# Queries turned two batches per step ahead of time, and three small pieces of work moved between engines

## The chip, the cores and the metric

The kernel runs on one core of one Trainium2 chip. The metric is the device time of one execution in microseconds (us), the median of several runs. Engines are named as the profile names them: PE is TensorE's matmul and PEld its weight load, DVE is VectorE, ACT is ScalarE, POOL is GpSimd, SP is SyncE, which only issues DMAs here.

## The reference, cut to what matters

The input `x` has 32 batches of 128 rows by 256 features, all float32. Each batch attends with 16 heads of width 16 to its own 128 context rows, and every row then goes through the feed-forward network of one of 8 experts.

```python
x = x + attention(layernorm(x), ctx, ctx) @ w_proj.T + b_proj     # 16 heads, softmax over 128
n = layernorm(x)
e = argmax(n @ Wr.T + br)                                         # one expert per row
h = relu(n @ W1[e].T + b1[e])                                     # 256 -> 1024
x = x + h @ W2[e].T + b2[e]                                       # 1024 -> 256
```

## The kernel before

One loop of numbered steps, from -7 to 54, is written out for each engine; each engine executes its own list in order, and semaphores tie the lists together. `s.has(lag)` says that batch `s.number - lag` is due at this stage in this step. With n the number of the step, the stages of attention are:

- The queries of batch n+3 are turned: `first_stats` or its three parts on DVE (mean and variance, L975, L996, L1005; step n+6's batch), an inverse root and a shift on POOL (L455, L436), the layer norm on ACT into `q_pad` (L512), four transposes on PE (`turn_queries`, L706), a copy to `q_t` on ACT (L533).
- The scores of batch n+2 go into `bank_s`, which is half of PSUM (L816, drawn by `pairings`, L594); DVE takes their row maximum (L1101) and PE turns it (L704); DVE adds it to the queries (L1086).
- Batch n: PE computes the scores again, transposed and with the maximum taken off (L771); ACT takes the exponential (L522) into `p_t`.
- Batch n-1: weighed sum (L738), copy on ACT (L508), transposes back, reciprocal and product on DVE (L1047, L1055), transposes and a copy (L541).
- Batch n-2: output projection on PE (L781), sum with the residual rows and the bias on DVE (L1018, from PSUM into `row`). The residual rows are loaded by SP (L376) into `xr_sb`, after `x2_done` says that the buffer is free, and POOL adds the bias (L461).
- Batch n-2, too: mean and variance on DVE (L1028, L1040, L1050). Batch n-3: inverse root and shift on POOL (L432 to L443), layer norm on ACT (L519), two transposes on PE (L835), copy on ACT (L537). Batch n-4: router logits on PE (L755), choice of the expert on DVE (L970 to L1008). Batch n-5: rank of each row among the rows of its expert (L748, L749, L954), its place (L984) and the counts so far (`taken`, L985) on DVE; an indirect DMA from POOL's queue scatters the rows into `routed` in HBM (L467).

`bank_s` holds the scores of batch n+2 until DVE has read them, then the shifted scores of batch n until ACT has read them, then those of batch n+3. So there is one cycle per step: exponential, scores, maximum, shifted scores, exponential.

`LEAD` is 16: from step 16 on, each step also works on one tile of 128 rows of one expert, gathered from `routed` (two layers, L602 and L612); DVE picks the experts of these tiles from step 13 on. In steps 0 to 15 attention runs alone, in steps 16 to 31 it shares PE with the tiles, and from step 32 on the tiles are alone; the last 11 tiles mix two experts.

The order on PE in a step below 16 is: weighed sum (n-1), rank (n-5), logits (n-4), shifted scores (n), projection (n-2), transposes back (n-1), maximum (n+1), queries (n+3), scores (n+2), normalised rows (n-3), outputs (n-1). The queries and the normalised rows share one bank of PSUM, so each waits for the other's copy:

```python
pe.wait_ge(norm2, b + 1)
if s.number < LEAD - 1:
    bank = bank_y
    pe.wait_ge(q_read, s.item(-3) + 1)
```

Of the kernel before, what the change touches and what calls it, by code (L numbers as in the profile page):

```python
# [17 lines left out]
P = 128  # L18
# [46 lines left out]
AFTER_A = NB + 1  # L65
FIRST, LAST = -7, max(LEAD + TILES + 2, NB + 5)


class Step:
# [23 lines left out]
    def has_mixed(self, lag):  # L93

        return FULL <= self.number - LEAD - lag < TILES

# [31 lines left out]
def build(nc, x, ctx_rows, ctx_heads, w_proj_t, b_proj, wr_t, b_r, w1_rows, w2_chunks, b1_cols, b2, consts, out):  # L128
# [4 lines left out]
    with ExitStack() as ctx:  # L133
# [43 lines left out]
        x_sb = [under(3, D * i, D) for i in range(4)]  # L177
        q_pad = [under(3, 4 * D + 512 * i, 512).rearrange("p (g j r) -> p g j r", g=PER, j=GROUPS) for i in range(2)]
        q_t = [under(4, 512 * i, 512).rearrange("p (g t) -> p g t", t=P) for i in range(4)]
# [12 lines left out]
        mv1, mv2 = ([sb(f"mv{n}{i}", [P, 2], F32) for i in range(2)] for n in (1, 2))  # L192
        ve1, ve2 = ([sb(f"ve{n}{i}", [P, 1], F32) for i in range(2)] for n in (1, 2))
        rs1 = [sb(f"rs1{i}", [P, 1], F32) for i in range(2)]
        nm1 = [sb(f"nm1{i}", [P, 1], F32) for i in range(2)]
# [39 lines left out]
        hid = [sb(f"hid{i}", [P, FC, P], F32) for i in range(2)]  # L235
        t_out = [sb(f"t_out{i}", [P, D], F32) for i in range(2)]
# [4 lines left out]
        x_in, k_in, row_out = sems("x_in", 4), sems("k_in", 4), sems("row_out", 4)  # L241
# [9 lines left out]
        proj_done, x2_done = sem("proj_done"), sem("x2_done")  # L251
# [25 lines left out]
        KEEP_W1 = [LEAD + 4, LEAD + 6, LEAD + 8, NB - 2, NB + 1, NB + 2, NB + 4, NB + 6]  # L277
# [35 lines left out]
        def _(sp):  # L313
            def load_x(b):

                sp.dma_start(x_sb[b % 4][:, :], x_rows[b * P:b * P + P, :]).then_inc(x_in[b % 4], 16)
# [22 lines left out]
            def step(s):  # L339
# [18 lines left out]
                if s.has(-7, 4):  # L358
                    b = s.item(-7)
                    sp.wait_ge(norm1, b - 3)  # L360
                    load_x(b)
# [32 lines left out]
                if s.number in KEEP_W1:  # L394
# [3 lines left out]
                    if e in (4, 5):  # L398
                        sp.wait_ge(shifted_done, NB)
# [12 lines left out]
        def _(pool):  # L412
# [12 lines left out]
            def step(s):  # L425
                if s.number == 0:
                    prepare()
                if s.has(3):
                    b = s.item(3)
                    r = row[b % 4]  # L430
                    pool.wait_ge(stats2, CHAIN * (b + 1))
                    pool.tensor_tensor(r[:, D + 1:D + 2], ve2[b % 2][:, :], const("power"), ALU.pow).then_inc(root2, 1)  # L432
                if s.has(-4):
                    b = s.item(-4)
                    pool.wait_ge(root1, b + 1)
                    pool.tensor_scalar(nm1[b % 2][:, :], mv1[b % 2][:, 0:1], rs1[b % 2][:, 0:1], -1.0, ALU.mult, ALU.mult).then_inc(shift1, 1)  # L436
                if s.has(3):
                    b = s.item(3)
                    r = row[b % 4]
                    pool.wait_ge(root2, b + 1)  # L440
                    pool.wait_ge(number_set, NUMBERS if b < 4 else NUMBERS + b - 3)
                    pool.tensor_tensor(r[:, D:D + 1], r[:, D:D + 1], const("round"), ALU.add).then_inc(number_set, 1)
                    pool.tensor_scalar(r[:, D + 2:D + 3], mv2[b % 2][:, 0:1], r[:, D + 1:D + 2], -1.0, ALU.mult, ALU.mult).then_inc(shift2, 1)  # L443
                if s.has_tile(2):
                    i = s.tile(2)
                    pool.wait_ge(y_read, 2 * (i + 1))
                    pool.indirect_dma_start(  # L447
                        out=out_rows, out_offset=bass.IndirectOffsetOnAxis(ap=t_id[i % 2][:, 0:1], axis=0),
                        in_=t_out[i % 2][:, :], in_offset=None, bounds_check=TOK - 1, oob_is_err=False).then_inc(t_done[i % 2], 16)
                if s.has(-5):  # L450
                    b = s.item(-5)
                    pool.wait_ge(stats1, CHAIN * (b + 1))
                    if b >= 2:
                        pool.wait_ge(norm1, b - 1)
                    pool.tensor_tensor(rs1[b % 2][:, :], ve1[b % 2][:, :], const("power"), ALU.pow).then_inc(root1, 1)  # L455
                if s.has(1):
                    b = s.item(1)
                    if b == 0:
                        pool.wait_ge(consts_in, CONSTS_IN)
                    pool.wait_ge(xr_in[b % 2], 16 * (b // 2 + 1))  # L460
                    pool.tensor_tensor(xr_sb[b % 2][:, :], xr_sb[b % 2][:, :], b_proj_sb[:, :], ALU.add).then_inc(xr_ready, 1)  # L461
                if s.has(5):
# [6 lines left out]
                        in_=row[b % 4][:, :], in_offset=None).then_inc(row_out[b % 4], 16)  # L469
            for n in range(FIRST, LAST + 1):  # L470
                step(Step(n))
# [7 lines left out]
        def _(act):  # L479
# [24 lines left out]

            def step(s):
# [3 lines left out]
                if s.has(-4):  # L509
                    b = s.item(-4)  # L510
                    act.wait_ge(shift1, b + 1)
# [60 lines left out]
        def _(pe):  # L572
# [149 lines left out]
            def step(s):  # L722
# [94 lines left out]
                if s.number == -2:  # L817
                    turn_queries(s)
# [346 lines left out]
```

## Time and profile before

| | |
|---|---|
| median of three runs | 526.3 us (526.05 to 527.54) |
| the profiled execution | 527.34 us, of which 524.9 us is the span of the trace |
| PE busy | 496.9 us (95%) |
| PEld busy | 402.7 us (77%) |
| DVE busy | 321.5 us (61%) |
| ACT busy | 276.7 us (53%) |
| POOL busy | 150.5 us (29%) |
| exponentials (one per step 0 to 31) | first starts at 17.5 us, last at 337.6 us |
| DMA | 93.38 MB, mean 178 GB/s |

A step is read here as the time from the start of one exponential on ACT (L522) to the start of the next; "period n" begins with the exponential of step n. Periods 3 to 12 take 6.92 us each, 13 to 15 take 7.11, 8.89 and 8.95, period 16 takes 12.65, periods 17 to 28 take 13.80 and period 29 takes 13.36. Busy shares count an instruction from its start to its end; matmuls overlap, so PE's are not PE at its peak. PEclk is the granted clock of TensorE, 1.00 being the full one.

### The profile page before, as it was taken

How to read it: one execution, taken by the hardware profiler on the slowest of the kernel's cores; microseconds unless marked ns; L12 is line 12 of the kernel's file. 1: busy time of each engine (PE TensorE's matmuls, PEld its weight loads, DVE VectorE, ACT ScalarE, POOL GpSimd, SP SyncE). 2: the span in 40 equal slices, each digit the busy share in tenths (PEclk: the TensorE clock that was granted, in tenths of full speed). 3: DMA queues.
4: the chain of work that ended last, by engine and by line, in shares of the span. 5: the costliest groups of instructions: out<-in, count | busy, mean ns of one | idle time of the engine just before them, and what ended most of it. 6: DMA issues, size and time to landing. Idle time of an engine off the chain costs nothing. (4 is left out here: it accounts for less than half of the span.)

```text
span 524.9 us, 16730 instructions
## 1 busy us (share of the span) xinstructions
PE 496.9 (95%) x5807; PEld 402.7 (77%) x5807; DVE 321.5 (61%) x1518; ACT 276.7 (53%) x660; POOL 150.5 (29%) x274
## 2 busy tenths in 40 slices
PE   8679999998999999999999999999999899999992
PEld 8567777786888888888888888898999855555451
DVE  6668888897755566555555555444446658777420
ACT  3456667774654444554555444444333437675761
POOL 3323555534323333323332222223221101010111
PEclk9899999998999999999999999999999999999997
DMA  6565666758644464657444435436788634544200
GB/s 195 163 190 179 203 190 206 249 179 317 205 133 142 149 235 145 235 163 243 155 154 155 153 134 214 134 122 216 279 286 280 214 130 160 174 147 182 102 4 0
DMA packets 38480, 93.38 MB, mean 178 GB/s; under 512 B 5757, under 2 KB 24448, under 8 KB 32640
## 3 DMA queue, kind: packets, MB, share of 16 engines
q1 hardware_dynamic: 34848, 83.40, 47.9%
q0 software_dynamic: 3264, 8.66, 4.4%
q8 instruction: 48, 0.79, 0.6%
q10 hardware_dynamic: 288, 0.28, 0.2%
q14 instruction: 32, 0.26, 0.1%
HBM read 82.40 MB, written 10.43 MB: 177 GB/s over the span
## 5 line engine op out<-in xcount | busy, mean ns | idle before, releaser
L612 PE MATMUL second<-w_sb,hid 128*128 x400 | 96.4, 384 | 1.0 <-issue 1.0
L447 POOL DMA_INDIRECT out<-t_out,t_id x36 | 36.7, 1020 | 183.7 <-DVE t_id L1094 183.7
L594 PE MATMUL scores<-w_all 32*128 32x128 f32 x2048 | 76.8, 287 | 9.9 <-DVE w_all L1101 5.5
L489 ACT ACTIVATE hid<-hidden,b_now 128x128 f32<-128x128 f32 x164 | 46.7, 368 | 71.6 <-PE hidden L602 71.6
L594 PEld LDWEIGHTS scores<-w_all 32*128 32x128 f32 x2048 | 64.9, 190 | 23.8 <-issue 16.3
L522 ACT ACTIVATE p_t<-scores 128x2048 f32<-128x2048 f32 x32 | 60.1, 1877 | 38.7 <-PE scores L594 38.7
L602 PE MATMUL hidden<-t_nt,w_now 128*128 128x128 f32 x656 | 79.9, 275 | 0.0
L612 PEld LDWEIGHTS second<-w_sb,hid 128*128 128x128 f32 x400 | 72.1, 190 | 9.6 <-issue 1.9
L1101 DVE TENSOR_REDUCE w_all<-scores 128x16 f32<-128x2048 f32 x32 | 73.2, 2286 | 7.5 <-PE scores L594 6.8
L602 PEld LDWEIGHTS hidden<-t_nt,w_now 128*128 128x128 f32 x656 | 77.1, 192 | 0.4
L461 POOL TENSOR_TENSOR w_all<-w_all,b_proj_sb 128x256 f32<-128x256 f32 x32 | 23.2, 725 | 87.6 <-DMA w_all<-in_x 87.6
L1018 DVE TENSOR_TENSOR w_all<-mixed,w_all 128x256 f32<-128x256 f32 x32 | 13.6, 425 | 52.2 <-PE mixed L781 52.2
L640 PE MATMUL second<-w_sb,hid 128*64 x176 | 39.8, 379 | 0.8 <-ACT hid L497 0.8
L640 PE MATMUL second<-w_now,hid 128*64 128x256 f32 x176 | 39.8, 379 | 0.0
L467 POOL DMA_INDIRECT routed<-w_all,spot_i x32 | 33.0, 1033 | 21.7 <-DVE spot_i L984 16.2
L640 PEld LDWEIGHTS second<-w_sb,hid 128*64 128x64 f32 x176 | 24.0, 137 | 17.6 <-issue 6.8
L781 PE MATMUL mixed<-w_proj_sb,w_all 128*128 128x256 f32 x128 | 36.7, 410 | 0.0
L432 POOL TENSOR_TENSOR w_all<-ve,cst 128x1 f32<-128x1 f32 x32 | 18.1, 565 | 60.5 <-DVE ve L1050 60.4
L738 PE MATMUL weighed<-p_t,w_all 128*17 128x128 f32 x1024 | 35.0, 278 | 0.0
L502 ACT ACTIVATE w_now<-w_sb 128x1024 f32 x22 | 23.2, 1055 | 18.0 <-PE second L640 18.0
L497 ACT ACTIVATE hid<-scores,b_more 128x64 f32<-128x64 f32 x88 | 32.5, 373 | 0.0
L497 ACT ACTIVATE hid<-scores,b_now 128x64 f32<-128x64 f32 x88 | 31.9, 364 | 0.0
(137 smaller groups left out, 926.2 us busy)
## 6 DMA issues: line engine op xcount, KB each, us to landing
w_now<-in_w_rows SPq DMA_DIRECT2D x36, 1024.0 KB, 5.6
w_all<-in_x SPq DMA_DIRECT2D x64, 128.0 KB, 3.1
w_all<-in_ctx_heads SPq DMA_DIRECT2D x32, 256.0 KB, 3.2
w_sb<-in_w_chunks SPq DMA_DIRECT2D x16, 512.0 KB, 5.0
w_all<-in_w_rows SPq DMA_DIRECT2D x8, 1024.0 KB, 8.4
w_all<-in_ctx_rows SPq DMA_DIRECT2D x32, 136.0 KB, 3.1
t_in<-routed SPq DMA_DIRECT2D x25, 136.0 KB, 2.2
t_in<-routed SPq DMA_DIRECT2D x22, 68.0 KB, 2.1
```

The costliest lines, as they stand in the source:

```text
L447: pool.indirect_dma_start(out=out_rows, out_offset=bass.IndirectOffsetOnAxis(ap=t_id[i % 2][:, 0:1], axis=0), in_=t_out[i % 2][:, :], in_o ...
L467: pool.indirect_dma_start(out=routed, out_offset=bass.IndirectOffsetOnAxis(ap=spot_i[b % 4][:, 0:1], axis=0), in_=row[b % 4][:, :], in_off ...
L489: act.activation(hid[i % 2][:, n, :], src[:, c, :], ACT.Relu, bias=b1_now[i % 2][:, n:n + 1]).then_inc(hid_read, 1)
L497: act.activation(hid[i % 2][:, n, band(j)], bank_s[:, 4 + n, band(j)], ACT.Relu, bias=b1[i % 2][:, n:n + 1]).then_inc(mixed_read, 1)
L522: act.activation(p_t[:, :, :], bank_s[:, :, :], ACT.Exp, scale=SCALE).then_inc(exp_done, 1)
L594: last = pe.matmul(bank_s[:, PER * j + g, :], left[rows, g, :], right[rows, g, :], start=True, stop=True)
L602: last = pe.matmul(bank[:, c, :], w1_now[i % 3][:, k, f:f + P], t_nt[i % 2][:, k, :], start=(k == 0), stop=(k == KC - 1))
L612: last = pe.matmul(bank_y[:, 0:D], hid[i % 2][:, n, :], w2, start=(n == 0), stop=(n == FC - 1))
L640: last = pe.matmul(bank_y[band(j), 0:D], hid[i % 2][:, n, band(j)], w2, start=(n == 0), stop=(n == FC - 1))
L738: last = pe.matmul(bank_v[32 * j:32 * j + DH + 1, P * g:P * g + P], v_one[b % 2][:, h, :], p_t[:, h, :], start=True, stop=True)
L781: last = pe.matmul(bank_m[:, 0:D], o_t[:, c, :], w_proj_sb[:, c, :], start=(c == 0), stop=(c == KC - 1))
L1101: dve.tensor_reduce(smax[:, :, DH:DH + PER], bank_s[:, :, :].rearrange("p (j g) s -> p j g s", j=GROUPS), AX.X, ALU.max).then_inc(row_max, 1)
```

## The change

- **Queries.** `turning(lag)` replaces the fixed distance of three batches. Up to step 3 one batch is turned per step, in steps 4 to 14 two are, in steps 15 to 17 one, and after step 17 none is left. The first of a pair is turned ahead of the shifted scores, the second where the only one stood. The ring of `q_t` grows from 4 to 16 buffers, that of `x_sb` and of the small statistics from 4 (or 2) to 8; so the loads of w1 that overwrite these places are put in another order (`KEEP_W1`). DVE's statistics, POOL's roots and shifts, ACT's layer norms and copies and SP's loads of x double with it, three, two, one, none and four steps ahead.
- **Residual sum.** ACT copies the projection from PSUM to `proj_sb` (after the exponential and the layer norm), and POOL adds `xr_sb` to it at the end of its step. The statistics of the sum move on DVE from the step of batch n-2 to that of n-3, behind the choice and behind the second batch's query statistics. The wait that holds the next load of residual rows is still on `x2_done`.
- **Places and counts.** `spot_i` and `taken` move from DVE to POOL, ahead of the scatter.
- **Order.** In the diff below the parts follow each other as: schedule, loads of w1, loads of x on SP, POOL's last instruction, ACT's step, PE's extra turn behind the logits, DVE's statistics. ACT's layer norm of batch n-3 moves from before to behind the exponential. POOL's list is: shifts of the queries, place and counts, scatter of n-5, scatter of a tile, bias of n-1, root and shift of n-3, roots of the queries, sum of n-2.

```diff
+PAIRS_FROM, PAIRS_TO = 4, LEAD - 2
+Q_RING = 16
+X_RING = 8
+    def turning(self, lag):
+        at = self.number - lag
+        if at < PAIRS_FROM:
+            return [b for b in [at + 3] if b >= 0]
+        if at <= PAIRS_TO:
+            return [2 * at - 1, 2 * at]
+        return [b for b in [at + PAIRS_TO] if b < NB]
...
-        KEEP_W1 = [LEAD + 4, LEAD + 6, LEAD + 8, NB - 2, NB + 1, NB + 2, NB + 4, NB + 6]
+        KEEP_W1 = [LEAD + 9, LEAD + 13, NB + 1, LEAD + 3, LEAD + 6, NB + 2, NB + 4, NB + 6]
...
-                if s.has(-7, 4):
-                    b = s.item(-7)
-                    sp.wait_ge(norm1, b - 3)
-                    load_x(b)
+                for b in s.turning(-4):
+                    if b >= 4:
+                        if b >= X_RING:
+                            sp.wait_ge(norm1, b + 1 - X_RING)
+                        load_x(b)
...
+                if s.has(2):
+                    b = s.item(2)
+                    pool.wait_ge(xr_ready, b + 1)
+                    pool.wait_ge(proj_read, b + 1)
+                    if b >= 4:
+                        pool.wait_ge(row_out[b % 4], 16 * (b // 4))
+                    pool.tensor_tensor(row[b % 4][:, 0:D], proj_sb[:, :], xr_sb[b % 2][:, :], ALU.add).then_inc(x2_done, 1)
...
+                for b in s.turning(0)[:-1]:
+                    keep_queries(b, bank_y)
+                for b in s.turning(-1)[:1]:
+                    normalise(b)
+                if s.has(0):
+                    act.wait_ge(shifted_done, s.item(0) + 1)
+                    act.activation(p_t[:, :, :], bank_s[:, :, :], ACT.Exp, scale=SCALE).then_inc(exp_done, 1)
                 if s.has(3):
                     b = s.item(3)
                     r = row[b % 4]
                     act.wait_ge(shift2, b + 1)
                     act.activation(x2n[:, :], r[:, 0:D], ACT.Identity, bias=r[:, D + 2:D + 3], scale=r[:, D + 1:D + 2]).then_inc(norm2, 1)
-                if s.has(0):
-                    act.wait_ge(shifted_done, s.item(0) + 1)
-                    act.activation(p_t[:, :, :], bank_s[:, :, :], ACT.Exp, scale=SCALE).then_inc(exp_done, 1)
+                if s.has(2):
+                    b = s.item(2)
+                    act.wait_ge(proj_done, b + 1)
+                    if b >= 1:
+                        act.wait_ge(x2_done, b)
+                    act.activation(proj_sb[:, :], bank_m[:, 0:D], ACT.Copy).then_inc(proj_read, 1)
...
+                for b in s.turning(0)[-1:]:
+                    keep_queries(b, bank_y if s.number < LEAD - 1 else bank_m)
+                for b in s.turning(-1)[1:]:
+                    normalise(b)
...
+                for b in s.turning(0)[:-1]:
+                    turn_queries(s, b)
...
+                for b in s.turning(-3)[1:]:
+                    first_stats(b)
+                if n3:
+                    dve.wait_ge(x2_done, b3 + 1)
+                    if b3 >= 1:
+                        dve.wait_ge(stats2, CHAIN * b3)
+                    dve.bn_stats(st2[:, :], row[b3 % 4][:, 0:D]).then_inc(stats2, 1)
+                    dve.wait_ge(stats2, CHAIN * b3 + 1)
+                    if b3 >= 2:
+                        dve.wait_ge(shift2, b3 - 1)
+                    dve.bn_aggr(mv2[b3 % 2][:, :], st2[:, :]).then_inc(stats2, 1)
+                    dve.wait_ge(stats2, CHAIN * b3 + 2)
+                    dve.tensor_scalar(ve2[b3 % 2][:, :], mv2[b3 % 2][:, 1:2], EPS, None, ALU.add).then_inc(stats2, 1)
...
-                if n2:
-                    r2 = row[b2_ % 4]
-                    dve.wait_ge(proj_done, b2_ + 1)
-                    dve.wait_ge(xr_ready, b2_ + 1)
-                    if b2_ >= 4:
-                        dve.wait_ge(row_out[b2_ % 4], 16 * (b2_ // 4))
-                    dve.tensor_tensor(r2[:, 0:D], bank_m[:, 0:D], xr_sb[b2_ % 2][:, :], ALU.add).then_inc(x2_done, 1)
```

## Rows read from the trace of the kernel before

**Rows 1.** Busy time by period: stretch, length, PE, PEld, DVE, ACT, POOL, PEclk, DMA.

```profile
59.63:66.55 6.92, 6.70 (x120) 5.48 (x121) 5.80 (x21) 4.81 (x8) 3.50 (x7) 1.00 0.62 194
108.06:115.17 7.11, 6.70 (x120) 5.48 (x121) 6.74 (x42) 4.81 (x7) 2.78 (x6) 1.00 0.43 123
115.17:124.06 8.89, 7.60 (x120) 6.27 (x120) 7.58 (x38) 4.82 (x7) 3.51 (x7) 0.88 0.95 308
124.06:133.02 8.96, 7.80 (x122) 6.21 (x123) 6.37 (x31) 5.09 (x9) 3.72 (x8) 0.92 0.85 290
297.47:311.26 13.79, 13.79 (x170) 12.07 (x171) 7.59 (x36) 6.54 (x15) 3.41 (x7) 1.00 0.39 132
311.26:324.62 13.36, 13.36 (x166) 11.65 (x167) 7.57 (x36) 6.06 (x14) 3.90 (x7) 1.00 0.39 133
```

**Rows 2.** Timeline of period 6: start, duration, engine, line, work, idle before.

```profile
59.63 1.88 ACT L522 ACTIVATE p_t<-scores 128x2048 f32<-128x2048 f32 x1 [0.38 <-PE scores L594]
...
61.56 0.98 PEld L594 LDWEIGHTS scores<-w_all 32*128 32x128 f32 x32 [0.18 <-ACT p_t L522]
...
61.65 0.60 ACT L533 ACTIVATE w_all<-second 128x512 f32<-128x512 f32 x1
...
62.06 0.57 POOL L432 TENSOR_TENSOR w_all<-ve,cst 128x1 f32<-128x1 f32 x1 [1.22 <-DVE ve L1050]
...
62.66 0.20 PEld L586 LDWEIGHTS second<-cst,w_all 128*128 128x128 f32 x2
...
62.89 2.28 DVE L1101 TENSOR_REDUCE w_all<-scores 128x16 f32<-128x2048 f32 x1
63.01 0.25 POOL L443 TENSOR_SCALAR w_all<-mv,w_all 128x1 f32<-128x1 f32 x1
63.09 0.20 PEld L586 LDWEIGHTS hidden<-cst,w_all 128*128 128x128 f32 x2 [0.23 <-issue]
...
63.14 0.38 ACT L537 ACTIVATE w_all<-second 128x256 f32<-128x256 f32 x1 [0.89 <-PE second L586]
...
63.46 0.79 PEld L738 LDWEIGHTS weighed<-p_t,w_all 128*17 128x17 f32 x32 [0.17 <-issue]
...
64.50 0.52 PEld L755 LDWEIGHTS mixed<-wr_sb,w_all 128*128 128x128 f32 x4
...
65.09 0.59 ACT L512 ACTIVATE w_all<-w_all,nm,rs 128x256 f32<-128x256 f32 x1
65.15 0.17 DVE L954 CUSTOM_DVE_ANT_0 spot_x<-mixed,hot 128x8 f32<-128x8 f32 x1
...
65.29 1.01 PEld L594 LDWEIGHTS scores<-w_all 32*128 32x128 f32 x32 [0.26 <-issue]
...
65.58 0.59 ACT L519 ACTIVATE w_all<-w_all 128x256 f32<-128x256 f32 x1
...
66.31 0.23 DVE L1008 TENSOR_SCALAR hot<-cst,top_f 128x8 bf16<-128x8 f32 x1
```

**Rows 3.** Timeline of DVE while the pipeline fills, query statistics alone.

```profile
2.84 0.43 DVE L931 BATCH_NORM_STATS2 st<-w_all 128x6 f32<-128x256 f32 x1 [0.52 <-DMA w_all<-in_x]
...
3.52 0.15 DVE L937 TENSOR_SCALAR ve<-mv 128x1 f32<-128x1 f32 x1
```

**Rows 4.** Timeline of period 14, the maximum on DVE.

```profile
119.51 2.28 DVE L1101 TENSOR_REDUCE w_all<-scores 128x16 f32<-128x2048 f32 x1
```

**Rows 5.** The page's costliest groups: busy us, mean ns, idle before and its releaser.

```profile
L461 POOL TENSOR_TENSOR w_all<-w_all,b_proj_sb 128x256 f32<-128x256 f32 x32 | 23.2, 725 | 87.6 <-DMA w_all<-in_x 87.6
L1018 DVE TENSOR_TENSOR w_all<-mixed,w_all 128x256 f32<-128x256 f32 x32 | 13.6, 425 | 52.2 <-PE mixed L781 52.2
```

**Rows 6.** Source line 376, the loads of the residual rows.

```profile
DMA to landing us min/median/max: 2.2/3.2/5.1
```

**Rows 7.** Timeline of period 12, a POOL and a DVE instruction that overlap.

```profile
107.21 0.73 POOL L461 TENSOR_TENSOR w_all<-w_all,b_proj_sb 128x256 f32<-128x256 f32 x1 [1.92 <-DMA w_all<-in_x]
...
107.43 0.52 DVE L985 TENSOR_TENSOR taken<-taken,hot 128x8 bf16<-128x8 bf16 x1
```

More of the change, by code:

```diff
@@ L191, in build @@
         st1, st2 = sb("st1", [P, 6], F32), sb("st2", [P, 6], F32)
[L192 to L195, printed above, removed]
+        mv1, mv2 = ([sb(f"mv{n}{i}", [P, 2], F32) for i in range(X_RING if n == 1 else 2)] for n in (1, 2))
+        proj_sb = sb("proj_sb", [P, D], F32)
+        ve1, ve2 = ([sb(f"ve{n}{i}", [P, 1], F32) for i in range(X_RING if n == 1 else 2)] for n in (1, 2))
+        rs1 = [sb(f"rs1{i}", [P, 1], F32) for i in range(X_RING)]
+        nm1 = [sb(f"nm1{i}", [P, 1], F32) for i in range(X_RING)]
         recip = sb("recip", [P, H], F32)
@@ L235, in build @@
         hid = [sb(f"hid{i}", [P, FC, P], F32) for i in range(2)]
+        hid_flat = hid[1][:, :, :].rearrange("p c t -> p (c t)")
+        x_sb = [under(3, D * i, D) for i in range(4)] + [hid_flat[:, D * i:D * i + D] for i in range(4)]
         t_out = [sb(f"t_out{i}", [P, D], F32) for i in range(2)]
@@ L437, in step @@
[L437 to L461, printed above, removed]
+                for b in s.turning(-1):
+                    pool.wait_ge(root1, b + 1)
+                    if b >= X_RING:
+                        pool.wait_ge(norm1, b + 1 - X_RING)
+                    pool.tensor_scalar(nm1[b % X_RING][:, :], mv1[b % X_RING][:, 0:1], rs1[b % X_RING][:, 0:1], -1.0, ALU.mult, ALU.mult).then_inc(shift1, 1)
@@ L462, in step @@
+                if s.has(5):
+                    b = s.item(5)
+                    pool.wait_ge(place, b + 1)
+                    pool.tensor_scalar(spot_i[b % 4][:, :], spot_f[:, :], float(E // 2 * REGION), None, ALU.add).then_inc(place_done, 1)
+                    pool.tensor_tensor(taken[:, :], taken[:, :], hot[b % 2][:, :], ALU.add).then_inc(taken_done, 1)
                 if s.has(5):
@@ L799, in step @@
                     first_layer(i, 0, bank_h)
-                if s.has(-3) and s.number != -2:
-                    turn_queries(s)
+                if s.number != -2:
+                    for b in s.turning(0)[-1:]:
+                        turn_queries(s, b)
                 if s.has(-1) and s.number < 0:
@@ L941, in step @@
                     prepare()
-                n1, n2, n4, n5, nw = (s.has(lag) for lag in (1, 2, 4, 5, -6))
-                b1_, b2_, b4, b5, bw = (s.item(lag) for lag in (1, 2, 4, 5, -6))
+                n1, n3, n4, n5 = (s.has(lag) for lag in (1, 3, 4, 5))
+                b1_, b3, b4, b5 = (s.item(lag) for lag in (1, 3, 4, 5))
+                between = s.turning(-3)[:1] if s.number >= 0 else []
                 pk, i = s.has_full(-PICK_AHEAD), s.tile(-PICK_AHEAD)
                 pn = PICK * i + 1
-                filling = s.number < 0
                 if n4:
@@ L970, in step @@
                     dve.tensor_tensor(logits[:, :], small[:, E:2 * E], b_r_sb[:, :], ALU.add).then_inc(logits_read, 1)
-                if nw and not filling:
-                    dve.wait_ge(x_in[bw % 4], 16 * (bw // 4 + 1))
-                    if bw >= 1:
-                        dve.wait_ge(stats1, CHAIN * bw)
-                    dve.bn_stats(st1[:, :], x_sb[bw % 4][:, :]).then_inc(stats1, 1)
+                for b in between:
+                    sum_queries(b)
                 if n4:
@@ L981, in step @@
                     dve.max(most[0:1, :], avail[0:1, :]).then_inc(pick, 1)
-                if n5:
-                    dve.wait_ge(place, b5 + 1)
-                    dve.tensor_scalar(spot_i[b5 % 4][:, :], spot_f[:, :], float(E // 2 * REGION), None, ALU.add).then_inc(place_done, 1)
-                    dve.tensor_tensor(taken[:, :], taken[:, :], h5, ALU.add).then_inc(taken_done, 1)
                 if n4:
@@ L991, in step @@
                     dve.max_index(most_at[0:1, :], most[0:1, :], avail[0:1, :]).then_inc(pick, 1)
-                if nw and not filling:
-                    dve.wait_ge(stats1, CHAIN * bw + 1)
-                    if bw >= 2:
-                        dve.wait_ge(shift1, bw - 1)
-                    dve.bn_aggr(mv1[bw % 2][:, :], st1[:, :]).then_inc(stats1, 1)
+                for b in between:
+                    mean_queries(b)
                 if n4:
```

153 lines of the change are left out of this document (88 added, 65 removed).

## Prediction

> **What bounds the kernel now.** I read the granted clock and busy times by period first, then one whole period as a timeline, then the list of waits. The run has two regimes.
>
> With tiles (periods 17 to 28) PE is the bound: it is busy for all of the 13.79 us of period 28, and 13.36 us is what period 29 takes, the first one without a turn of queries [rows 1]. So four transposes cost 0.43 us of the end there, and everything that other engines do in these periods is hidden.
>
> With attention alone (periods 3 to 12) a period takes 6.92 us and two chains are nearly equally long [rows 2]. One is the cycle over `bank_s`: exponential from 59.63 to 61.51, scores, maximum from 62.89 to 65.17, shifted scores from 65.29, and their weight load is 1.26 us ahead of the next exponential. The other is PE's own list between the scores and the shifted scores: normalised rows at 62.66, outputs at 63.09, weighed sum at 63.46, logits at 64.50, shifted scores at 65.29. The last of these waits 0.1 to 0.2 us for the maximum and the outputs some 0.2 us for DVE, so PE's list has about 0.4 us in hand. Other engines are not full (DVE 5.80, ACT 4.81, POOL 3.50 of 6.92 us) [rows 1], but each has a place in one of the chains.
>
> Periods 14 and 15 are another matter: 8.89 and 8.96 us [rows 1]. In 14 the maximum starts at 119.51, 4.34 us into the period [rows 4], against 3.26 in period 6 [rows 2]: DVE, which now picks tiles as well, first waits for the projection, and its in-order list drags the reciprocal and the maximum behind it. The granted clock is 0.88 in period 14 [rows 1], so part of it ran at 1.2 instead of 2.4 GHz, after PE had stood waiting.
>
> **The change part by part.**
>
> *Turns taken out of periods 18 to 28.* Eleven periods lose four transposes on the engine that is the bound: 11 x 0.43 = -4.7 us. Period 29 shows that nothing else comes up at once. The query work of ACT, DVE, POOL and SP that leaves these periods was hidden and is worth nothing.
>
> *Turns put into steps 4 to 14.* The second of a pair stands where one stood, under the exponential. The first stands behind the logits and ahead of the shifted scores, in periods 3 to 13. There 0.43 to 0.5 us of work meets the 0.4 us in hand. DVE no longer holds up the outputs, since it does no sum ahead of the reciprocal. I write the list from the weight load of the normalised rows N: weighed sum at N+0.57 (0.20 for the rows, 0.37 for the outputs), logits 1.04 later, first turn 0.56 later, shifted scores 0.50 later, exponential 1.26 later: N+3.93. The increments are differences in [rows 2], except 0.56 and 0.50, which I estimate from the logits' weight load of 0.52 and the turn's 0.43.
>
> *When N can be.* The normalised rows wait for ACT's copy of the second turn, as they share its bank. ACT's list behind the exponential is now layer norm, projection copy, query copy. An ACT instruction follows the one before 0.1 us before that one's end (65.09 to 65.58 for one of 0.59) [rows 2]; so the exponential passes 1.77, the norm 0.49, the projection copy 0.27 (0.38 by the copy at 63.14, which is also of 256 columns of PSUM), the query copy 0.60, and 0.05 to PE: N is 3.18 into the period, against 3.03 now. The period would be 3.18+3.93 = 7.1 us, 0.2 more than now. ACT's own list, with two copies and two norms more, sums to some 6.2 of these 7.1 us and lies just inside.
>
> *The norm of n-3 comes late.* This is the costly part. The sum is now made on POOL at the end of its step, and its statistics are taken one step later, in the same step as the layer norm that needs them. DVE starts a step when the logits are done, 0.65 after their weight load L (64.50 to 65.15). The choice up to `hot` starts 1.16 later (66.31) [rows 2]; taking out the place and the count doesn't shorten it, because each link of the choice waits for the one before. In steps 4 to 11 the second batch's statistics stand next: 0.12 for `hot`, then 0.68 to the third instruction [rows 3] and 0.08 to the next, and the sum's statistics take 0.68+0.15. They end at L+3.52. POOL then needs 0.09 and about 1.07 for root, round and shift: 62.06 to 63.26 now, with the queries' shift in between [rows 2]. The norm can start at L+4.72. The exponential starts at L+0.56+0.50+1.26 and lets the norm go at L+4.09. So the norm is 0.63 us late, and late next are the projection copy, the query copy, the normalised rows, and with them the next logits. That closes a cycle: 4.72, +1.41 to N, +1.61 to the next logits = 7.74 us per step. Eight steps (4 to 11) cost 0.82 each: +6.6 us. In steps 3, 12 and 13 DVE has one batch's statistics less there (0.76), the norm is in time (13, with picks, barely), and they cost 0.2 each: +0.6 us.
>
> *DVE relieved in periods 14 and 15.* The sum, 0.425 us and a wait for PE (52.2 us in all) [rows 5], is out of DVE's list. The picks can run before the reciprocal. Period 14 then has its maximum at about 3.1, right behind the scores, and no first turn: 3.1+2.28+0.11+1.26 = 6.8 us instead of 8.89. In period 15 copies for the first tile stand ahead of the maximum, about 0.9 us of them; I put it at 4.0, which gives 7.65 instead of 8.96. Together -3.4 us. Bounds: nothing, if PE still stands and the clock still falls, and -3.9, if both come to 6.9 plus one tile's turn.
>
> *The sum on POOL.* An add of 256 columns takes 725 ns there and 425 ns on DVE [rows 5]. POOL's list in steps 4 to 13 is about 5.5 us of 7.7. It has a loop of its own: sum done, SP issues the next residual rows, they land 2.2 to 5.1 us later (median 3.2) [rows 6], bias 0.73, root and shift 1.07, two roots 1.1, next sum 0.73. With 3.2 that is 7.0 us, hidden below 7.74. In it the rows have 4.0 us before they hold up the root. At nothing for the sum; the bound is a landing of 4.5, which makes the loop 8.3. SP loses nothing else: its loads of x, k and v stand ahead of this wait and are due a step later.
>
> *Port.* `taken` on DVE takes 0.52 us in period 12 and ends at 107.95, when a POOL instruction ends that began at 107.21 [rows 7]. The Trainium skill (SBUF — State Buffer, "SBUF: two separate sides") states that a GpSimd instruction and a VectorE one with two SBUF inputs take a shared port pair as an exclusive lock. The trace agrees with it. By that rule the added POOL work could lengthen DVE's list, but the small adds with two SBUF inputs leave DVE before step 13, so the sum would be the same by rule and row until then; in 13 to 15 it would take up to 0.6 us per period from the relief, some 1.5 us in all.
>
> *Places, counts, the w1 order.* 0.1 to 0.2 us on POOL each, ahead of a scatter that nobody waits for within a step; nothing. The w1 loads moved are needed at step 41 and lie at least five steps ahead; nothing. In periods 16 and 17 I take no change.
>
> **The sum.** -4.7 + 6.6 + 0.6 - 3.4 = -0.9 us on 527.3 us (524.9 of span and 2.4 around it), so 526.4. The median of the runs is 1.0 below the profiled execution; the same difference gives 525.4 us. The measurement can tell about 0.3% (1.6 us) from no change, so this is inside it. Steps 4 to 11 at 7.5 or 7.95 instead of 7.74 move it by -1.9 or +1.7: the forecast's own range is 523 to 528.
>
> **Rivals.**
>
> *The norm is not late.* If DVE reaches the sum's statistics 0.6 us earlier, or POOL's three small instructions take half, steps 4 to 11 take 7.1: 8 x 0.62 = 5.0 us less, 520.4 us. For it speaks that 0.63 is the difference of two long sums. Against it: every term is a row.
>
> *The residual rows bind (slower).* POOL waits for the rows that its own late sum has released. From a landing of 4.0 us on it holds the root; at 4.5 us the loop is 8.3 us and steps 4 to 13 pay 0.55 each, or 5.5 us: 530.9. For it: POOL waits for these loads in all 32 steps today, 87.6 us in all [rows 5], the slowest takes 5.1 [rows 6], and x loads double. Against it: today k and v are in the queue ahead of them, and then they would have landed.
>
> *No relief in 14 and 15.* The stall and the clock's fall stay: +3.4 us, 528.8 us. For it: the picks remain, and the port.
>
> *The change moves nothing where PE is full.* Then -4.7 is missing, 530.1 us. Period 29 speaks against it.
>
> **Chances.** Forecast 0.48, norm not late 0.24, residual rows 0.15, no relief 0.10, PE 0.03. Faster by over 0.3% (below 524.7) are the second and two fifths of the forecast: 0.43. Slower (above 527.9) are the last three and a little of the forecast: 0.30. The same: 0.27. The range is 520 to 530.5 us: it leaves out part of the second and half of the third case.
>
> **What would show it.** Periods 18 to 28 at 13.36. Periods 4 to 11 near 7.7, with ACT idle before the norm (L519) and POOL's root named as releaser; at 7.1 the first rival holds; near 8.3, with POOL's bias add waiting for the load and its root behind, the second. The maximum at 3.1 in period 14. The forecast fails if the clock falls in the early periods, where PE would now stand for 0.7 us in each: half the clock there cost period 14 over 1 us.

## The result and the profile after

The change makes the kernel slower: 542.6 us median (541.0 to 545.6, 6 runs) against 526.9 us (525.8 to 528.6, 6 runs) on the same chip, a ratio of 1.031 [1.029, 1.034]. The forecast was 525.4 us. The profiled execution takes 543.33 us with a span of 541.5, 16.6 more than before.

The windows by period come first, as in [rows 1]. They are, in order, periods 3, 7, 9, 12, 14, 15, 18 and 28. The columns are stretch, length, PE, PEld, DVE, ACT, POOL, PEclk, DMA share, GB/s.

```profile
39.34:46.86 7.52, 6.93 (x122) 5.76 (x123) 6.08 (x19) 6.06 (x10) 3.93 (x9) 1.00 0.31 91
73.66:81.99 8.33, 6.99 (x124) 5.80 (x125) 6.29 (x22) 6.07 (x10) 5.42 (x13) 1.00 0.58 173
90.42:103.95 13.53, 10.07 (x124) 8.03 (x124) 7.42 (x27) 6.17 (x10) 6.71 (x14) 0.71 0.57 167
120.15:128.17 8.02, 6.99 (x124) 5.81 (x125) 5.62 (x24) 6.06 (x11) 5.42 (x13) 1.00 0.81 267
136.16:143.94 7.78, 6.49 (x120) 5.46 (x121) 6.32 (x29) 4.97 (x8) 4.34 (x10) 1.00 0.92 303
143.94:153.52 9.58, 6.89 (x122) 5.67 (x123) 8.38 (x32) 5.36 (x9) 4.70 (x10) 1.00 0.83 291
180.37:193.72 13.35, 13.35 (x166) 11.63 (x167) 8.43 (x35) 6.33 (x15) 4.99 (x10) 1.00 0.43 134
313.98:327.34 13.36, 13.36 (x166) 11.64 (x167) 8.33 (x34) 6.36 (x16) 5.01 (x10) 1.00 0.43 140
```

With tiles, a period takes 13.36 us, as forecast, and the two regimes can be read apart: all of the loss is where attention runs alone. No engine is full there in period 7 (PE 6.99, DVE 6.29, ACT 6.07, POOL 5.42 of 8.33 us), so a chain of waits sets the period. Summed over the span, in us against before:

| periods | forecast | after | root first | root and statistics | root on top | pairs only |
|---|---|---|---|---|---|---|
| 3, 12, 13 | +0.6 | +2.6 | +1.3 | +0.8 | +0.5 | +0.6 |
| 4 to 11 | +6.6 | +17.9 | +7.3 | +3.4 | +1.9 | +1.7 |
| 14, 15 | -3.4 | -0.5 | -0.7 | -2.1 | -2.6 | -1.7 |
| 18 to 28 | -4.7 | -4.8 | -4.8 | -4.8 | -4.8 | -4.8 |
| the rest | 0 | +1.4 | +0.9 | +0.4 | -0.7 | +0.5 |
| span | -0.9 | +16.6 | +4.0 | -2.2 | -5.8 | -3.7 |

The four columns on the right are experiments told below; sums can be off by 0.1 by rounding. The chain in the early periods is in the timeline of period 7 of after, which answers [rows 2]: start, duration, engine, line, work, idle before. "SPq" is SP issuing a DMA.

```profile
74.78 0.15 DVE L1083 TENSOR_SCALAR ve<-mv 128x1 f32<-128x1 f32 x1
74.82 0.72 POOL L478 TENSOR_TENSOR w_all<-w_all,b_proj_sb 128x256 f32<-128x256 f32 x1 [0.38 <-DMA w_all<-in_x]
...
75.51 0.57 POOL L483 TENSOR_TENSOR w_all<-ve,cst 128x1 f32<-128x1 f32 x1
...
76.32 0.26 POOL L487 TENSOR_SCALAR w_all<-mv,w_all 128x1 f32<-128x1 f32 x1
...
76.62 0.60 ACT L566 ACTIVATE w_all<-w_all 128x256 f32<-128x256 f32 x1 [1.07 <-POOL w_all L487]
...
77.62 0.74 POOL L499 TENSOR_TENSOR w_all<-proj_sb,w_all 128x256 f32<-128x256 f32 x1
77.86 0.60 ACT L540 ACTIVATE w_all<-w_all,nm,rs 128x256 f32<-128x256 f32 x1
78.09 0.20 PEld L635 LDWEIGHTS second<-cst,w_all 128*128 128x128 f32 x2 [1.50 <-ACT w_all L566]
...
78.48 0.33 SPq L334 DMA_DIRECT2D w_all<-in_x  x1
...
78.86 0.43 SPq L338 DMA_DIRECT2D w_all<-in_ctx_heads  x1
79.35 1.60 SPq L389 DMA_DIRECT2D w_all<-in_ctx_rows  x1
...
81.00 0.43 SPq L395 DMA_DIRECT2D w_all<-in_x  x1
...
83.25 0.72 POOL L478 TENSOR_TENSOR w_all<-w_all,b_proj_sb 128x256 f32<-128x256 f32 x1 [0.48 <-DMA w_all<-in_x]
...
83.94 0.57 POOL L483 TENSOR_TENSOR w_all<-ve,cst 128x1 f32<-128x1 f32 x1
```

DVE has the statistics of the sum ready at 74.93, but POOL takes the root at 75.51 only, because the bias add (L478) stands ahead of it and has waited for the residual rows. The layer norm (L566) is 1.07 us late by that, and PEld stands for 1.50 us before the normalised rows (L635). What made the rows late is on SP. The sum on POOL (L499) that frees their buffer ends at 78.36. The rows are issued at 81.00, because SP's list has the second load of x ahead of them, and that one waits for ACT's second query norm (L540, ends 78.46), which itself stands behind the late norm. The loop closes: second norm 77.86, load of x +0.62, rows issued +2.52, bias +2.25, root +0.69, and from the root to the next second norm as in this period, 77.86 - 75.51 = 2.35. That is 8.43 us, the length of period 8. Of the 2.52 us, 1.17 are the issue of L389, which takes 1.60 us here and 0.43 in the median of its 32.

The loop holds the kernel in periods 6 to 9, where the bias add waits for the load by 0.33, 0.38, 0.48 and 2.51 us. In period 5 and from 10 to 12 (8.27, 8.14, 8.06 and 8.02 us) it follows the scatter without a wait, and in 11 and 12 the norm is still 0.80 and 0.76 us late. What holds the root there is POOL's own list, as in period 11:

```profile
111.84 1.08 POOL L464 DMA_INDIRECT routed<-w_all,spot_i  x1 [0.65 <-issue]
112.96 0.74 POOL L478 TENSOR_TENSOR w_all<-w_all,b_proj_sb 128x256 f32<-128x256 f32 x1
113.65 0.59 POOL L483 TENSOR_TENSOR w_all<-ve,cst 128x1 f32<-128x1 f32 x1
```

The loop has no slack for a late landing. Period 9 as a timeline of after, and then the window behind it:

```profile
93.70 0.71 POOL L478 TENSOR_TENSOR w_all<-w_all,b_proj_sb 128x256 f32<-128x256 f32 x1 [2.51 <-DMA w_all<-in_x]
...
95.49 0.60 ACT L566 ACTIVATE w_all<-w_all 128x256 f32<-128x256 f32 x1 [3.19 <-POOL w_all L487]
...
96.96 0.28 PEld L635 LDWEIGHTS second<-cst,w_all 128*128 128x128 f32 x2 [3.63 <-ACT w_all L566]
```

```profile
96.96:106.20 9.24, 9.21 (x85) 7.24 (x86) 2.71 (x17) 5.06 (x8) 4.93 (x12) 0.50 0.62 170
```

The rows, issued at 89.50, reached POOL at 93.70, 4.20 us later against 2.25 in the step before. PEld stood for 3.63 us (PE itself for 3.46), and then the granted clock was 0.50, that is 1.2 GHz, for 9.24 us. In period 4, where the bias add waited for its load too, a shorter stop of 1.86 us (PE 1.70) was followed by 3.4 us at 0.52. So period 9 took 13.53 and period 4 took 10.24 us; against 8.3 the two cost 7.2 us more. The Trainium skill (TensorE: Matmul & The Clock Gate, "The HAM clock gate") says that TensorE's default state is throttled and activity releases it; the fall behind each of these stops agrees with it.

The maximum of period 14 starts at 139.33, 3.17 into the period, against 4.34 in [rows 4]. Period 15 did less well; DVE and POOL in the timeline of after:

```profile
144.13 1.08 POOL L464 DMA_INDIRECT routed<-w_all,spot_i  x1 [0.65 <-issue]
...
144.72 1.28 DVE L1086 TENSOR_SCALAR chosen<-cst,most_f 1x8 f32<-1x8 f32 x1
145.24 0.73 POOL L478 TENSOR_TENSOR w_all<-w_all,b_proj_sb 128x256 f32<-128x256 f32 x1
...
149.86 2.29 DVE L1156 TENSOR_REDUCE w_all<-scores 128x16 f32<-128x2048 f32 x1 [0.33 <-PE scores L643]
```

An instruction of 8 elements took 1.28 us, where the same line took 0.21 at 136.73, and it ended within 0.05 us of POOL's bias add. It had begun 0.52 us before that add, beside the scatter. In the kernel of "root first", told below, the root stands behind the scatter in place of the bias add:

```profile
131.16 1.09 POOL L464 DMA_INDIRECT routed<-w_all,spot_i  x1 [0.65 <-issue]
...
131.76 0.46 DVE L1086 TENSOR_SCALAR chosen<-cst,most_f 1x8 f32<-1x8 f32 x1
```

There the instruction takes 0.46 us and ends 0.03 before the scatter; in "root on top", where POOL is idle when it starts (124.28), it takes 0.21. The length differs with POOL's order alone, though not always by as much: at 128.73 of the change, with the bias add behind the scatter too, it takes 0.38. In the change the maximum came 5.92 into the period, where I had put 4.0.

Last, the list of waits of after: engine, line, waited for, us in total, times, longest.

```profile
ACT w_all L566 <- POOL w_all L487: 38.9, 30, 5.7
...
POOL w_all L478 <- DMA w_all<-in_x: 22.9, 9, 7.3
...
PEld second L635 <- ACT w_all L566: 16.6, 10, 3.6
```

POOL waits far less for the residual rows than before (22.9 us against 87.6 in [rows 5]). The loss is not in the size of this wait but in what now stands behind it, and in POOL's list where there is no wait.

### The profile page after: what moved, and what is told of

Read it like the earlier page. It is cut to its first block and busy times, and to the rows that moved or that the text cites. A ratio compares the mean times of both kernels' runs of the same rounds, so it can differ in the third digit from the quotient of the medians.

```text
span 541.5 us, 16920 instructions
## 1 busy us (share of the span) xinstructions
PE 499.5 (92%) x5807; PEld 404.1 (75%) x5807; DVE 334.5 (62%) x1422; ACT 285.3 (53%) x692; POOL 188.9 (35%) x370
## 5 line engine op out<-in xcount | busy, mean ns | idle before, releaser
L457 POOL TENSOR_SCALAR spot_i<-spot_f 128x1 uint32<-128x1 f32 x32 | 7.6, 236 | 141.0 <-DVE spot_f L1025 141.0
L464 POOL DMA_INDIRECT routed<-w_all,spot_i x32 | 35.2, 1099 | 21.4 <-issue 21.4
L1025 DVE CUSTOM_DVE_ANT_0 spot_x<-mixed,hot 128x8 f32<-128x8 f32 x32 | 5.3, 166 | 59.6 <-PE mixed L805 58.0
L566 ACT ACTIVATE w_all<-w_all 128x256 f32<-128x256 f32 x32 | 19.2, 600 | 38.9 <-POOL w_all L487 38.9
L635 PE MATMUL second<-cst,w_all 128*128 128x128 f32 x140 | 24.2, 291 | 16.2 <-ACT w_all L549 15.6
L786 PE MATMUL weighed<-p_t,w_all 128*17 128x128 f32 x1024 | 36.5, 286 | 0.0
L499 POOL TENSOR_TENSOR w_all<-proj_sb,w_all 128x256 f32<-128x256 f32 x32 | 24.4, 762 | 24.0 <-issue 21.3
```

The source lines that it names most:

```text
L464: pool.indirect_dma_start(out=routed, out_offset=bass.IndirectOffsetOnAxis(ap=spot_i[b % 4][:, 0:1], axis=0), in_=row[b % 4][:, :], in_off ...
L499: pool.tensor_tensor(row[b % 4][:, 0:D], proj_sb[:, :], xr_sb[b % 2][:, :], ALU.add).then_inc(x2_done, 1)
L786: last = pe.matmul(bank_v[32 * j:32 * j + DH + 1, P * g:P * g + P], v_one[b % 2][:, h, :], p_t[:, h, :], start=True, stop=True)
```

## The experiments

All are measured against the kernel before, run beside them. Each edit is to the changed kernel.

| run | median us (runs) | ratio to before | most of periods 4 to 11, us |
|---|---|---|---|
| the change | 542.6 (6) | 1.031 [1.029, 1.034] | 8.05 to 8.43, with 10.24 and 13.53 |
| root first | 529.7 (10) | 1.0065 [1.0044, 1.0086] | 7.84 |
| rows early, four buffers | 535.2 (4) | 1.017 [1.013, 1.020] | 8.00 |
| rows before x | 535.2 (4) | 1.016 [1.010, 1.022] | 8.00 |
| statistics order | 539.6 (4) | 1.023 [1.016, 1.030] | 7.15 to 9.03, with two of 11.6 |
| root and statistics | 524.6 (10) | 0.997 [0.9946, 0.9995] | 7.34 |
| root on top | 522.0 (8) | 0.992 [0.989, 0.995] | 7.14 |
| moves only | 551.1 (4) | 1.049 [1.043, 1.054] | 8.00 |
| pairs only | 523.0 (7) | 0.994 [0.992, 0.997] | 7.14 |
| rows before x, places on DVE | 537.6 (4) | 1.023 [1.019, 1.026] | 8.19 |
| root on top, places on DVE | 522.2 (5) | 0.994 [0.991, 0.996] | 7.14 to 7.25 |

**Root first.** The root, round and shift of n-3 go ahead of the bias add on POOL.

```diff
@@ POOL's step, behind the scatter of a tile
-                if s.has(1):   # wait for the rows, add the bias
-                    ...
                 if s.has(3):   # root, round, shift
                     ...
+                if s.has(1):   # wait for the rows, add the bias
+                    ...
```

> POOL's root, round and shift of batch n-3 stand ahead of its bias add, so the root no longer waits for the landing of the residual rows; nothing else changes. Theory A (the rows, issued late, hold the root and with it the layer norm, the copies and the next logits): periods 4 to 11 fall from 8.3 to the 7.7 to 7.9 us that DVE's statistics allow, ACT's norm waits 0.7 us in place of 1.1, and the two periods in which the clock fell (10.2 and 13.5 us) fall too; in all 529 to 532 us against 542.6. Rival B (POOL's list as a whole is too long, 5.5 us of work behind the place of DVE, so its order doesn't matter): periods stay at 8.2 to 8.4 and the time at 540 or more.

It takes 12.9 us off the change. Period 8 as a timeline of this kernel:

```profile
79.20 0.15 DVE L1083 TENSOR_SCALAR ve<-mv 128x1 f32<-128x1 f32 x1
79.45 0.57 POOL L477 TENSOR_TENSOR w_all<-ve,cst 128x1 f32<-128x1 f32 x1 [0.56 <-DVE ve L1083]
...
80.26 0.27 POOL L481 TENSOR_SCALAR w_all<-mv,w_all 128x1 f32<-128x1 f32 x1
80.48 0.73 POOL L487 TENSOR_TENSOR w_all<-w_all,b_proj_sb 128x256 f32<-128x256 f32 x1
80.56 0.60 ACT L566 ACTIVATE w_all<-w_all 128x256 f32<-128x256 f32 x1 [0.59 <-POOL w_all L481]
```

The root now waits for DVE, and the norm is 0.59 us late: this is the chain of the prediction, at 7.84 us instead of 7.74. Everything that stood ahead of the root behind the scatter, the wait for the rows and the bias add itself, is out of the way here; DVE's statistics are the next bound under them.

**Rows early, and rows before x.** Two ways to have the residual rows in time. The first issues them at the head of SP's step and gives them four buffers (two small tiles were moved for room); the second only changes the place on SP.

```diff
@@ SP's step, ahead of the loads of x, k and v (both kernels)
+                if s.has(1):
+                    b = s.item(1)
+                    if b >= 2:                       # four buffers: b >= 4
+                        sp.wait_ge(x2_done, b - 1)   # four buffers: b - 3
+                    sp.dma_start(xr_sb[b % 2][:, :], ...)
```

> Four buffers of residual rows in place of two, and SP issues their load first in its step, ahead of the loads of x, k and v and of the wait for the queries' norm that the loads of x carry. Theory A: POOL's bias never waits, periods 4 to 11 take 7.7 to 7.9 us, 528 to 531 us in all. Rival B (POOL's list): 8.2 or more per period and 540 us. Rival C (DMA bandwidth, the doubled loads of x crowd the queue): the rows still land late and the periods stay above 8.

> The change with one line of SP's list moved: the residual rows are issued ahead of the loads of x, k and v. Two buffers as in the change, so they still wait for POOL's sum. Theory A': what made the rows late is less that sum than SP's order, in which they stand behind a load of x that waits for the second norm of the queries, and behind three issues of 0.4 to 1.6 us. Then periods 5 to 13 fall from 8.3 to the 8.0 us that e2 shows as the bound of POOL's list (place, count, scatter, bias, root), no period takes over 9 us before 14, and the time is 533 to 537 us. Rival: the sum itself is what the rows wait for; then the periods stay at 8.2 to 8.4 and the time above 540 us.

Both give 535.2 us and periods of 8.00, with no long one among 4 to 12; their period 15 is long in its place (10.95 us, at 0.84 of the clock). So it was SP's order and not the buffer, whose release by POOL's sum I had named. The first is above the 528 to 531 us that I expected, since a third bound stands under the rows. Period 9 in the timeline of the kernel with two buffers, from the end of period 8 on:

```profile
84.74 0.17 DVE L1025 CUSTOM_DVE_ANT_0 spot_x<-mixed,hot 128x8 f32<-128x8 f32 x1 [0.92 <-PE mixed L805]
...
85.00 0.24 POOL L457 TENSOR_SCALAR spot_i<-spot_f 128x1 uint32<-128x1 f32 x1 [1.81 <-DVE spot_f L1025]
...
86.06 1.08 POOL L464 DMA_INDIRECT routed<-w_all,spot_i  x1 [0.65 <-issue]
...
87.18 0.74 POOL L478 TENSOR_TENSOR w_all<-w_all,b_proj_sb 128x256 f32<-128x256 f32 x1
...
87.48 0.15 DVE L1083 TENSOR_SCALAR ve<-mv 128x1 f32<-128x1 f32 x1
...
87.87 0.58 POOL L483 TENSOR_TENSOR w_all<-ve,cst 128x1 f32<-128x1 f32 x1
...
88.99 0.60 ACT L566 ACTIVATE w_all<-w_all 128x256 f32<-128x256 f32 x1 [0.74 <-POOL w_all L487]
```

The bias waits for nothing now. What holds the root is POOL's own list: place, 0.65 us until the scatter starts, the scatter's 1.08, the bias. The root starts 3.13 after `spot_x`; DVE's statistics end at 2.89, where the prediction has 2.87 (3.52 less 0.65). The list is a third loop, between the two. Against before, periods 4 to 11 cost 17.9 us in the change, 8.7 with the rows ahead of x and 7.3 with the root first: the rows' place on SP is some 9 us of it and POOL's list 1.4.

**Statistics order.** On DVE the sum's statistics go ahead of the second batch's.

```diff
@@ DVE's step, behind hot
-                for b in s.turning(-3)[1:]:
-                    first_stats(b)
                 if n3:
                     dve.wait_ge(x2_done, b3 + 1)
                     ...
+                for b in s.turning(-3)[1:]:
+                    first_stats(b)
```

> The change with DVE's order alone altered: the statistics of the sum ahead of those of the second batch of queries. The forecast before the result took DVE's list as what makes the norm late. If the rows and POOL's list are what holds the root (theory A), this gives nothing: periods 8.2 to 8.4, 541 to 544 us. If DVE's list had a part in it, the periods fall by up to 0.6 us and the time to 535 us.

Alone it gives 3 us in the medians, between my two expectations, and the runs of the two kernels overlap (537.0 to 545.0 against 541.0 to 545.6 us), so no gain is shown. The rows still come late: its profiled execution, the slowest of its four runs, has long periods (5, 9 and 10 with 11.63, 9.03 and 11.62, and 15 with 12.49). A bound can't be lifted from under another one.

**Root and statistics, and root on top.** Both edits above together; then the root also goes ahead of place, counts and scatter.

> e1 (root ahead of the bias) and e8 (statistics of the sum first) together. With the rows out of the way DVE's statistics are the longest of the three: periods 4 to 11 should fall from 7.84 to 7.2 to 7.3 us, the level of e1's period 12, in all 524 to 526 us. If POOL's place, count and scatter are as long as DVE's list, they stay above 7.5 and the time above 527 us.

> As e5, with POOL's root and shift moved further up, ahead of place, count and scatter. If POOL's scatter is the last thing that delays the root in e5, periods 4 to 11 fall to 7.1 us, the level of e4, and the time to 523 to 525 us; if not, both kernels are equal within 0.2%. The place, the count and the scatter then wait for DVE's statistics of the sum, some 1 us, which nobody should feel.

The first gives 7.34, the second 7.14, which is the 7.1 of the prediction's PE and ACT lists. The 0.2 between them is the scatter: in the first its span ends at 91.04 and the root starts at 91.07. The windows of the second kernel for periods 8, 14 and 15:

```profile
73.90:81.04 7.14, 6.98 (x124) 5.80 (x125) 6.26 (x22) 5.98 (x10) 5.38 (x12) 1.00 0.67 204
116.80:123.64 6.84, 6.55 (x120) 5.48 (x121) 6.46 (x30) 5.03 (x8) 4.63 (x10) 1.00 0.77 232
123.64:132.02 8.38, 6.90 (x122) 5.69 (x123) 6.71 (x31) 5.37 (x10) 4.63 (x10) 1.00 1.02 378
```

The clock is whole in all three. At 522.0 us this is the lowest median of the study, 0.8% below before.

**Moves only.** One batch per step as before, old rings and old w1 order; sum, places and counts stay moved.

```diff
-Q_RING = 16
-X_RING = 8
+Q_RING = 4
+X_RING = 4
@@ def turning(self, lag)
-        if at < PAIRS_FROM:
-            return [b for b in [at + 3] if b >= 0]
-        if at <= PAIRS_TO:
-            return [2 * at - 1, 2 * at]
-        return [b for b in [at + PAIRS_TO] if b < NB]
+        return [b for b in [at + 3] if 0 <= b < NB]
```

> One batch of queries turned per step, rings and w1 order as before, but the sum, places and counts moved as in the change. Theory A: with single loads and no second copy the rows are issued earlier and the loop of the rows is near 7 us; periods 3 to 13 take 7.0 to 7.1, period 14 about 7 and period 15 about 9, in all 524 to 528 us. Rival D (the moved sum alone is the loss, pairs or not): periods of 7.7 or more and 533 us or more.

It is the slowest of all, 551.1 us. Periods 6 to 11 are at 8.00 with half the query work, so the moves alone are enough to fill them. And periods 18 to 28, where I had put the moves at nothing, take 14.35 instead of 13.80. A window and one row of the timeline of this kernel, period 19:

```profile
184.75:199.10 14.35, 13.99 (x170) 12.12 (x171) 8.47 (x38) 7.33 (x17) 5.82 (x12) 1.00 0.43 130
```

```profile
188.33 0.63 PE L629 MATMUL mixed<-cst,w_all 128*128 128x128 f32 x4 [0.36 <-ACT proj_sb L566]
```

The turn of the queries waits 0.36 us of the 0.55 for the projection's copy, which stands behind the exponential and a norm that POOL made late. In the full change nobody turns queries any more by then, so this cost is covered.

**Pairs only.** The turning in pairs stays; sum, its statistics, places and counts go back to DVE, the norm goes back ahead of the exponential, and POOL has its old order.

```diff
@@ DVE's step
+                if n2:
+                    ...
+                    dve.tensor_tensor(r2[:, 0:D], bank_m[:, 0:D], xr_sb[b2_ % 2][:, :], ALU.add).then_inc(x2_done, 1)
@@ POOL's step and ACT's step
-                    pool.tensor_tensor(row[b % 4][:, 0:D], proj_sb[:, :], xr_sb[b % 2][:, :], ALU.add).then_inc(x2_done, 1)
-                    act.activation(proj_sb[:, :], bank_m[:, 0:D], ACT.Copy).then_inc(proj_read, 1)
```

> Two batches of queries per step as in the change, but the sum, its statistics, places and counts stay on DVE as before, and ACT's layer norm of batch n-3 stays ahead of the exponential. Theory A: no late norm; the first turn costs PE 0.2 to 0.4 us in each of periods 3 to 13 (7.1 to 7.3 us), periods 18 to 28 take 13.36, in all 523 to 526 us against 526.5 before. Rival E (the pairs themselves are the loss, since PE and ACT have no room for them): periods of 7.7 or more and 531 us or more.

523.0 us, and 7.14 in periods 4 to 11. The pairs carry the whole gain of the change; the moves between engines, in the order in which they were written, took it away and 16 us more. In the best order found (root on top) the moves have a ratio to before of 0.992 [0.989, 0.995] against 0.994 [0.992, 0.997] without them: the intervals overlap, so it is not shown that they are worth anything on top of the pairs.

**Places and counts on DVE.** In "rows before x" and in "root on top".

```diff
@@ POOL's step
-                    pool.tensor_scalar(spot_i[b % 4][:, :], spot_f[:, :], float(E // 2 * REGION), None, ALU.add).then_inc(place_done, 1)
-                    pool.tensor_tensor(taken[:, :], taken[:, :], hot[b % 2][:, :], ALU.add).then_inc(taken_done, 1)
@@ DVE's step, behind the first link of the choice: the same two with dve
```

> The residual rows are issued ahead of the loads of x, k and v as in the run with only that order changed (periods 5 to 11 of 8.00 us, 535.2 us), and places and counts go back to DVE. Theory, that POOL's in-order list (place 0.24, count 0.19, the 0.65 us before the scatter, the scatter, the bias, the root) is what holds those periods at 8.00: the list loses about 0.4 to 1.1 us a period, the periods fall to the next bound, DVE's statistics at about 7.84, and period 12 to 7.3 to 7.6; 8 periods by 0.16 and 0.5 make some 1.5 to 3 us, 532 to 534 us. Rival, that the rows' landing still holds them: periods stay at 8.00 and the time within 1 us of 535.2.

> The best version so far (root and sum's statistics ahead, root also ahead of the scatter; 522.0 us, periods of 7.12 to 7.14) with places and counts back on DVE. Theory, that with root at the top of POOL's list the place and the count lie beside other work on either engine: periods stay 7.12 to 7.2, time 521.5 to 523.5. Rival, that their move off DVE is what lets it keep up with two batches of query statistics: periods 4 to 11 rise by DVE's place and count, 0.2 to 0.3 us each, to 7.3 to 7.4, and the time to 524 to 525.

The first went the other way than I expected: 8.19 instead of 8.00. The timeline of that kernel, end of period 8:

```profile
84.52 0.17 DVE L1020 CUSTOM_DVE_ANT_0 spot_x<-mixed,hot 128x8 f32<-128x8 f32 x1 [1.09 <-PE mixed L800]
...
85.09 0.14 DVE L1047 TENSOR_SCALAR spot_i<-spot_f 128x1 uint32<-128x1 f32 x1
...
86.04 1.06 POOL L459 DMA_INDIRECT routed<-w_all,spot_i  x1 [3.08 <-DVE spot_i L1047]
```

The scatter starts 0.81 us after the end of the place (85.23) here, and 0.82 after it (85.24) with the place on POOL. So the 0.65 us of idle time were not a cost of the two small instructions; the scatter starts that long after its place whoever makes it. On DVE the place comes behind a query statistic, and the scatter starts 1.52 instead of 1.32 after `spot_x`: these are the 0.19 us per period. With the root on top nothing waits for the scatter, and the same edit is worth nothing: 522.2 against 522.0 us.

## Why the prediction was wrong

- **The step that failed** is "The sum on POOL". It says that the rows have 4.0 us before they hold up the root, and "SP loses nothing else: its loads of x, k and v stand ahead of this wait and are due a step later". That those loads stand ahead is exactly the fault. The load of x waits for a norm that is now late and runs until 78.46 of a step begun at 73.66, and the rows queue behind it. I asked what is behind SP's wait for `x2_done`, and not what is ahead of the rows; an issue of 1.60 us among the three between was in no row that I had read. The loop is 8.3 to 8.4 us at a landing of 2.2 us, while the rival on the rows wanted 4.5 us for the same period. Its mechanism (bias waits, root behind it) is what happened, with another releaser and no margin. Against the forecast, periods 4 to 11 cost 11.4 us more: 3.1 in the six of 8.05 to 8.43 us (49.5 against 6 x 7.74), and 8.3 in the two long ones (23.8 against 2 x 7.74). Of the 3.1 some 1.6 are what POOL's list at 8.00 would cost in six periods by itself, an estimate from 6 x 0.26; the rest and the 8.3 go with the rows.
- **The clock.** It was named as what makes the forecast fail, and priced in no case, which is part of why the range ended at 530.5, 12 us short. The forecast had PE stand for 0.7 us per period; PEld stood for 1.45 to 1.61 us in periods 5 to 8 of the change with the clock at 1.00, and the clock fell behind the stops of 1.86 and 3.63 us.
- **Places and counts at nothing.** Right as a cost of the instructions. But the step left out where the scatter, moved with them ahead of the bias, stands: in front of the root, at 8.00 us once the rows are in time (with the bias add behind it) and at 7.34 once the statistics are. This is the second step that failed: periods 12 and 13 were forecast at 0.2 us each and take 8.02 and 7.99 in the change, without a wait for the rows, and 7.34 and 7.33 with the root first.
- **The norm of n-3 comes late.** Right in kind and size: 7.84 us against 7.74, and DVE's statistics 2.89 after `spot_x` against 2.87, in kernels where nothing slower covers them. In the changed kernel it is hidden under the rows and POOL's list. The rival "norm not late" at 7.1 is what the two reordered lists give. Two of the sums don't come out of their terms: 3.52, 0.09 and 1.07 make 4.68 and not 4.72, and the loop of the rows adds up to 6.8 us and not 7.0, and to 8.1 and not 8.3 at a landing of 4.5; the 0.04 and 0.2 us have no row.
- **Turns out of periods 18 to 28.** -4.8 us against -4.7; that no other wait comes up holds too.
- **Periods 14 and 15.** Forecast 6.8 and 7.65, measured 7.78 and 9.58. In 14 the maximum comes at 3.17 as forecast, but the norm is late there too (1.02 us, by POOL's shift), PE's list behind it reaches the shifted scores only at 142.70, and they start 1.1 us after the maximum's end; with the root first the period is 6.94 us. In 15 the maximum is 1.9 us later than I put it, of which DVE's 1.28 us instruction is 1.07. Even in root on top, where that instruction takes 0.21, it comes 4.71 into the period, and the period takes 8.38 us against 7.65. And the relief was not all the sum's: pairs only, with the sum still on DVE, has 1.7 us of it. The prediction's sentence on the port took 0.6 us per period for such a hold. The Trainium skill (SBUF — State Buffer, "SBUF: two separate sides") calls it an exclusive lock. The lengths of `chosen` agree with it in the main: 1.28 us with scatter and bias add beside it, 0.46 with the scatter, 0.21 with POOL idle at its start. The 0.38 at 128.73, with the same two beside it, stays open.
- **Without a run of its own:** the 1.4 us of the rest of the span, why the rows of period 9 landed 2 us later than others, and why period 15 takes 10.21 us with root first and 10.96 with rows before x, at a granted clock of 0.83 and 0.84.

## What to carry to other kernels

When work is moved onto an engine with an in-order list, write out for each instruction behind it what is late next, and follow that list until it closes on itself: each queue in the circle (SP's too) counts with everything ahead of the item, not only with its own wait. An instruction that waits for a DMA shouldn't stand ahead of the link that a critical chain needs; putting three small instructions first was worth 12.9 us here, and reordering both engines' lists turned a loss of 3.1% into a gain of 0.8%. Measure the parts of a change alone, too: the pairs by themselves gave 0.6%, and the moves are not shown to add to it. Where a loop has no slack, price the long stop as well as the mean one: the two long periods here took 23.8 us where two at 8.3 would take 16.6, and 10.4 us of them ran at 0.50 and 0.52 of the clock.

## What the runs showed of the hardware that was not expected

- SP's issue of one load (L389) takes 0.43 us in the median but up to 1.63 us, and 1.39 to 1.63 in each of periods 5 to 9 of after. It stands in the loop there, with 1.0 to 1.2 us a period. It is not bound to that line: with the rows ahead of x, the issue of L338 takes 1.58 us at 76.08 and 1.32 at 92.06, and L394, the line that was L389, 0.44 and 0.43 behind it. What makes an issue long was not tried.
- The indirect DMA on POOL starts 0.81 to 0.82 us after the end of the instruction that makes its addresses, whether this is on POOL or on DVE.
- Two stops of PEld of 1.86 and 3.63 us were followed by 3.4 and 9.24 us at 0.52 and 0.50 of the clock, while stops of 1.45 to 1.61 us in periods 5 to 8 left it at 1.00.
- An instruction of 8 elements on DVE (`chosen`) that takes 0.21 us with POOL idle took 0.46 when it began beside POOL's indirect DMA, and 0.38 and 1.28 where an add on POOL followed that DMA at once.
